# Second product, residual, row norm, transposes and router of the last graph transition, interleaved in five pieces

**Profile.** One profiled execution on the slowest core, in us unless ns is written; L12 is line 12 of the kernel. 1 busy time (PEld: TensorE's weight loads), 2 busy tenths in 40 slices (PEclk: granted clock), 3 DMA queues, 4 the chain that ended last, 5 costly groups with the idle time before them and its releaser, 6 DMA issues. The chain is left out here.

```text
span 2677.3 us, 52353 instructions
## 1 busy us (share of the span) xinstructions
PE 2329.0 (87%) x14280; PEld 1945.8 (73%) x14281; DVE 1485.2 (55%) x5131; ACT 1087.5 (41%) x2320; POOL 1277.9 (48%) x1191
## 2 busy tenths in 40 slices
PE   2379999998997899999899779888899999999997
PEld 1356666666665566666666559788899999999997
DVE  7365665656654665566565482655534555554543
ACT  3442333333325333233333236444455444444443
POOL 3636666666660576666666420576201232323322
PEclk9999999999998899999999985999899999999999
DMA  6287777777787676667666670233103333333322
GB/s 142 59 241 225 222 213 224 213 213 223 208 255 246 199 203 192 194 191 199 194 196 196 192 183 0 85 97 90 29 20 84 74 76 75 76 75 59 63 44 36
DMA packets 194170, 388.66 MB, mean 145 GB/s; under 512 B 32654, under 2 KB 116416, under 8 KB 193129
## 3 DMA queue, kind: packets, MB, share of 16 engines
q0 software_dynamic: 100960, 266.28, 37.9%
q1 hardware_dynamic: 66022, 88.45, 11.5%
q10 hardware_dynamic: 27042, 32.60, 3.9%
HBM read 299.71 MB, written 87.41 MB: 145 GB/s over the span
## 5 line engine op out<-in xcount | busy, mean ns | idle before, releaser
L577 POOL DMA_INDIRECT gathered_parts<-table,gnn x900 | 861.3, 957 | 543.2 <-issue 366.5
L1027 PE MATMUL PS<-parts,counts 125*125 125x512 f32 x2500 | 691.1, 404 | 37.0 <-ACT counts L753 37.0
L1027 PEld LDWEIGHTS PS<-parts,counts 125*125 125x125 f32 x2500 | 465.0, 189 | 153.4 <-issue 31.9
L753 ACT CAST counts<-PS 125x500 fp32r<-125x500 f32 (+1 forms) x650 | 350.4, 601 | 361.1 <-PE PS L987 356.5
L1015 PE MATMUL PS<-gathered_parts,slot_hot 128*125 128x512 f32 x900 | 400.0, 449 | 31.1 <-DVE slot_hot L1383 25.2
L655 POOL DMA_INDIRECT out<-H,TOKEN x104 | 186.3, 1791 | 451.7 <-DVE TOKEN L1630 418.8
L1383 DVE TENSOR_SCALAR slot_hot<-gnn 128x125 fp32r<-128x125 f32 x900 | 243.6, 302 | 268.0 <-PE PS L1015 266.2
L1377 DVE TENSOR_SCALAR window_hot<-iota_keys,gnn 128x250 f16<-128x250 f16 x1250 | 367.2, 297 | 7.6 <-issue 6.5
L1378 DVE TENSOR_SCALAR low_hot<-iota_low,gnn 128x128 f16<-128x128 f16 x1250 | 333.0, 267 | 0.0
L1166 PE MATMUL PS<-weight,slot_gelu_parts 128*128 128x256 f32 x2496 | 311.8, 284 | 8.5 <-DVE slot_gelu_parts L1612 8.5
L1166 PEld LDWEIGHTS PS<-weight,slot_gelu_parts 128*128 128x128 f32 x2496 | 302.1, 190 | 10.4 <-DVE slot_gelu_parts L1612 10.4
(11 more groups left out here) (217 smaller groups left out, 2563.1 us busy)
## 6 DMA issues: line engine op xcount, KB each, us to landing
table<-parts SPq DMA_DIRECT2D x50, 448.0 KB
gathered_parts<-table,gnn POOLq DMA_INDIRECT x900
H<-slots SPq DMA_DIRECT2D x51, 265.0 KB, 2.8
slots<-gnn ACTq DMA_DIRECT2D x48, 265.0 KB
z<-gnn SPq DMA_DIRECT2D x100, 125.0 KB, 3.4
loaded<-in_w1p ACTq DMA_DIRECT2D x7, 1024.0 KB, 5.1
loaded<-in_w2p ACTq DMA_DIRECT2D x7, 1024.0 KB, 9.3
z_tiles<-z SPq DMA_DIRECT2D x4, 1500.0 KB, 13.5
```

What stands on the lines that cost most here:

```text
L577: nc.gpsimd.indirect_dma_start(out=GATHERED[:, q % RING, k % PER, :].bitcast(F32), out_offset=None, in_=tables[layer], in_offset=bass.Indi ...
L753: nc.scalar.copy(A32[0:NODE, :, 2 * WIN * p:2 * WIN * p + wide * WIN].rearrange("q h (w d) -> q h w d", d=WIN), count_psum[p % 4][0:NODE, ...
L1027: nc.tensor.matmul(sum_psum[0], A32[0:NODE, h, :], H2[0:NODE, h, :], start=h == 0, stop=False)
```

**Old kernel.**

| | us |
|---|---|
| median of 3 runs | 2678.57 (2674.29 to 2684.7) |
| the profiled execution, time | 2679.05 |
| its span | 2677.3 |
| TensorE (PE) busy | 2329.0 (87%) |
| VectorE (DVE) busy | 1485.2 (55%) |
| ScalarE (ACT) busy | 1087.5 (41%) |
| GpSimd (POOL) busy | 1277.9 (48%) |
| mean granted TensorE clock | 0.964 |

**Task.**

```python
def _gin_conv(x, src, dst, n, W1, b1, gamma, beta, W2, b2):
    agg = jax.ops.segment_sum(x[src], dst, num_segments=n)
    h = x + agg
    h = jax.nn.relu(_batchnorm(h @ W1 + b1, gamma, beta))
    return jax.nn.relu(h @ W2 + b2)                  # @ W2: the second product

x = x + gnn(_layernorm(x))                           # two such convolutions
t = _layernorm(x)                                    # the row norm
rw = softmax(t @ Wr)                                 # the router, 8 experts
x = x + gelu(t @ W1s + b1s) @ W2s + b2s + routed(t)  # top 2 experts of each row
```

**Patch.** In the second layer the second product of piece g, with residual, statistics and moments, is now followed on every engine by the row norm, transposes and router of piece g-1; after the last piece come the router pieces 3 and 4. The pieces are 4, 4, 6, 6 and 5 chunks instead of 2, 4, 6, 6 and 7, for both layers. The features lie by chunk, so that a chunk of them covers exactly its own two tiles of `z`. The transposed rows have buffers of their own (`RT2`), in the place of `SUMT` and `ZT`. Row statistics follow the residual of the same chunk instead of that of the chunk before.

```diff
-ZPIECE = (0, 2, 6, 12, 18, CHUNKS)
+ZPIECE = (0, 4, 8, 14, 20, CHUNKS)
...
-        feat = FT[:, :].rearrange("p (k n) -> p k n", k=KD)
+        feats = FT[:, :].rearrange("p (c k n) -> p c k n", c=CHUNKS, k=KD)
...
+        TURNED_AT = room(words=2 * KD * CH)
+        SUMT, ZT = [[cut(GNN, TURNED_AT + (2 * j + i) * KD * NODE, [KD, NODE]) for i in range(2)] for j in range(2)]
+        RT2 = [cut(GNN, TURNED_AT + p * KD * CH, [KD, CH]) for p in range(2)]
...
 # ScalarE
+            def keep_turned2(c, p):
+                act.wait_ge(turned2, c + 1)
+                wait_count(act, feat2, c - 1)
+                nc.scalar.copy(RT2[p], turn_psum[p]).then_inc(half2, 1)
+
+            def turn_rows(c, p):
+                normalise(c + 1, 1 - p, staged2)
+                keep_turned2(c, p)
+
+            def normalise_piece(g):
+                act.wait_ge(moments_mid, g + 1)
+                start, stop = ZPIECE[g], ZPIECE[g + 1]
+                t = slice(2 * start, 2 * stop)
+                nc.scalar.activation(LN[:, 0, t], MV[:, t, 1], ACT.Sqrt, bias=EPST[0:NODE]).then_inc(ln2_std, 1)
+                act.wait_ge(ln2_ready, g + 1)
+                normalise(start, 0, staged2)
+                chunks(act, turn_rows, start, stop - 1)
+                keep_turned2(stop - 1, (stop - 1) % 2)
...
                         act.wait_ge(z_in[g], 32)
                         chunks(act, relu_norm, ZPIECE[g], ZPIECE[g + 1])
+                        if g:
+                            normalise_piece(g - 1)
+                if layer == 1:
+                    normalise_piece(len(ZPIECE) - 2)
...
 # TensorE
+            def route_piece(g):
+                start, stop = ZPIECE[g], ZPIECE[g + 1]
+                turn2(start, 0)
+                chunks(pe, router, start, stop - 1)
+                logits(stop - 1, (stop - 1) % 2)
...
-                chunks(pe, second_product)
+                if layer == 0:
+                    chunks(pe, second_product)
+                    continue
+                for g in range(len(ZPIECE) - 1):
+                    chunks(pe, second_product, ZPIECE[g], ZPIECE[g + 1])
+                    if g == 0:
+                        pe.wait_ge(ffn_small_in, 32)
+                    else:
+                        route_piece(g - 1)
+                route_piece(len(ZPIECE) - 2)
...
 # VectorE
                     if layer == 1:
-                        if not (isinstance(c, int) and c == 0):
-                            row_stats(c - 1)
                         dve.wait_ge(y_taken, c + base + 1)
                         v.scalar_tensor_tensor(out=X[:, ds(2 * c, 2), :], in0=TMP[:, p, :, :], scalar=0.0,
                                                in1=X[:, ds(2 * c, 2), :], op0=ALU.max, op1=ALU.add)\
                             .then_inc(x2_ready, 1)
+                        row_stats(c)
...
+                def route_piece(g):
+                    t = slice(2 * ZPIECE[g], 2 * ZPIECE[g + 1])
+                    layer_norm_scale(ln2_std, ln2_ready, g + 1, t)
+                    chunks(dve, route_in, ZPIECE[g], ZPIECE[g + 1])
...
                         dve.wait_ge(x_back[g], 32)
                         chunks(dve, take_y, ZPIECE[g], ZPIECE[g + 1])
-                    row_stats(CHUNKS - 1)
+                        dve.wait_ge(x2_stats, 2 * ZPIECE[g + 1])
+                        row_moments(moments_mid, slice(2 * ZPIECE[g], 2 * ZPIECE[g + 1]))
+                        if g:
+                            route_piece(g - 1)
+                    route_piece(len(ZPIECE) - 2)
```

More of the change, by code:

```diff
@@ L94, in build, with feat_chunk, feat_part @@
         FT_AT = nc.sbuf_base - 4 * KD * N
-        feat = FT[:, :].rearrange("p (k n) -> p k n", k=KD)
+        feats = FT[:, :].rearrange("p (c k n) -> p c k n", c=CHUNKS, k=KD)
+        def feat_chunk(c):
+            return feats[:, ds(c, 1), :, :].rearrange("p o k n -> p (o k) n")
+        def feat_part(c, k):
+            return feats[:, ds(c, 1), k, :].rearrange("p o n -> p (o n)")
         WORDS, FEAT_WORDS = 4 * KD * F, 2 * KD * BLOCK
@@ L142, in build @@
         SUM = [gnn(D)[0:NODE] for i in range(2)]
-        SUMT = [gnn(KD, NODE) for i in range(2)]
-        ZT = [gnn(KD, NODE) for i in range(2)]
+        TURNED_AT = room(words=2 * KD * CH)
+        SUMT, ZT = [[cut(GNN, TURNED_AT + (2 * j + i) * KD * NODE, [KD, NODE]) for i in range(2)] for j in range(2)]
+        RT2 = [cut(GNN, TURNED_AT + p * KD * CH, [KD, CH]) for p in range(2)]
         IOTAK = gnn_as("iota_keys", (KEYS,), F16, KEYS // 2)
@@ L601, in first_parts @@
                     pool.wait_ge(hidden, NF // 2 * c)
-                nc.gpsimd.tensor_copy(SHARED_FEAT[:, 0, :, :], feat[:, :, CH * c:CH * (c + 1)]).then_inc(first_high, 1)
+                nc.gpsimd.tensor_copy(SHARED_FEAT[:, 0, :, :], feat_chunk(c)).then_inc(first_high, 1)
                 pool.wait_ge(first_high, c + 1)
-                nc.gpsimd.tensor_tensor(SHARED_FEAT[:, 1, :, :], feat[:, :, CH * c:CH * (c + 1)],
+                nc.gpsimd.tensor_tensor(SHARED_FEAT[:, 1, :, :], feat_chunk(c),
                                         SHARED_FEAT[:, 0, :, :].bitcast(F32), ALU.subtract).then_inc(first_feat, 1)
@@ L686, in keep_turned0 @@
                 act.wait_ge(turned0, c + 1)
-                nc.scalar.copy(feat[:, :, ds(CH * c, CH)], turn_psum[p]).then_inc(feat0, 1)
+                nc.scalar.copy(feat_chunk(c), turn_psum[p]).then_inc(feat0, 1)
             def normalise0(c, p):
@@ L710, in stage_h0 @@
                 for k in range(KD):
-                    nc.scalar.activation(RT[p][:, k, :], feat[:, k, ds(CH * c, CH)], ACT.Identity,
+                    nc.scalar.activation(RT[p][:, k, :], feat_part(c, k), ACT.Identity,
                                          scale=BN[:, 3, k, 0:1], bias=BN[:, 5, k, 0:1]).then_inc(h0_staged, 1)
@@ L950, in _, with logits, turn2, router @@
             chunks(pe, turn_back)
+            def logits(c, p):
+                pe.wait_ge(half2, c + 1)
+                wait_count(pe, logit_kept, c - 1)
+                for i in range(2):
+                    for k in range(KD):
+                        t = nc.tensor.matmul(logit_psum[p][:, i, :], RT2[p][:, k, i * NODE:(i + 1) * NODE],
+                                             WR[:, k, :], start=k == 0, stop=k == KD - 1)
+                t.then_inc(logit_done, 1)
+            def turn2(c, p):
+                turn(c, p, staged2, turned2, (half2, 1), 2)
+            def router(c, p):
+                turn2(c + 1, 1 - p)
+                logits(c, p)
+            def route_piece(g):
[3 more added lines that the diff above has]
+                logits(stop - 1, (stop - 1) % 2)
             pe.wait_ge(gnnw_in, 16 * 4)
@@ L1287, in count0 @@
                 for k in range(KD):
-                    v.bn_stats(BNSTAT[:, k, ds(c, 1), :], feat[:, k, ds(CH * c, CH)].unsqueeze(1))\
+                    v.bn_stats(BNSTAT[:, k, ds(c, 1), :], feat_part(c, k).unsqueeze(1))\
                         .then_inc(bn0_counted, 1)
@@ L1453, in take_y, with route_in @@
                             .then_inc(x2_ready, 1)
+                        row_stats(c)
+                def route_in(c, p):
+                    dve.wait_ge(logit_done, c + 1)
+                    v.tensor_copy(feat_chunk(c), RT2[p]).then_inc(feat2, 1)
+                    v.tensor_copy(LOGIT[:, ds(2 * c, 2), :], logit_psum[p]).then_inc(logit_kept, 1)
+                def route_piece(g):
+                    t = slice(2 * ZPIECE[g], 2 * ZPIECE[g + 1])
+                    layer_norm_scale(ln2_std, ln2_ready, g + 1, t)
+                    chunks(dve, route_in, ZPIECE[g], ZPIECE[g + 1])
                 if layer == 0:
@@ L1461, in _ @@
                         chunks(dve, take_y, ZPIECE[g], ZPIECE[g + 1])
-                    row_stats(CHUNKS - 1)
[L1465 to L1475, removed]
+                        dve.wait_ge(x2_stats, 2 * ZPIECE[g + 1])
[3 more added lines that the diff above has]
+                    route_piece(len(ZPIECE) - 2)
+            dve.wait_ge(ln2_ready, len(ZPIECE) - 1)
             dve.wait_ge(logit_kept, CHUNKS)
@@ L1560, in feat_parts @@
                 dve.wait_ge(hidden, NF // 2 * c)
-                v.tensor_copy(SHARED_FEAT[:, 0, :, :], feat[:, :, ds(CH * c, CH)]).then_inc(feat_high, 1)
+                v.tensor_copy(SHARED_FEAT[:, 0, :, :], feat_chunk(c)).then_inc(feat_high, 1)
                 dve.wait_ge(feat_high, c - 1)
-                v.tensor_tensor(SHARED_FEAT[:, 1, :, :], feat[:, :, ds(CH * c, CH)],
+                v.tensor_tensor(SHARED_FEAT[:, 1, :, :], feat_chunk(c),
                                 SHARED_FEAT[:, 0, :, :].bitcast(F32), ALU.subtract).then_inc(shared_feat, 1)
```

**After the run.** Slower: a run takes 0.94% more time than it did.

The changed kernel takes 2704.53 us (median of 4 runs, 2701.3 to 2708.57), the kernel before 2679.53 us beside it: 1.0094 times as long, 95% interval 1.007 to 1.0118, or 25 us more.

A forecast was written before the change was run, and what follows sets the result against it. VectorE and load waits were taken to bound the second product, TensorE at half clock the router; minus 17 plus 36 gave near 19 us, taken as 15 for overlap with loads: 2693 us, range 2676 to 2708.

The forecast's parts named there:

- The seams: Second layer, switches between second product and router: refilling VectorE, ScalarE and TensorE in turn, plus 22 us, and returns, plus 6.
- four more starts of the router chain: From first moments to first router product, 5.4 us through three engines, paid five times instead of once: plus 22 us.
- three returns: Back to the second product after a router piece: first chunk 3.9 us, half of it new, plus 6 us, some hidden.
- Hidden seams: Some switches between product and router overlap the loads, so the sum near 19 us is taken as 15.
- The filled waits: Router pieces put into the second product's waits for loaded x can win the 13 us of waits.
- The weight split: Residual additions stretched from 0.68 to 3.74 us while GpSimd splits weights: perhaps 4 of 7 us won.
- The order of the statistics: Second product: row statistics now wait for the addition just ahead, an estimated 0.2 us a chunk, plus 5 us.
- The larger first piece: Four chunks instead of two in the first piece delay both layers' starts: plus 3 us.
- The clock: TensorE in the router pieces: idles at each seam, so its clock, 0.50 of full speed, isn't expected to recover.
- The strongest way to the other side: Products between keep TensorE at full speed: router chunks 2.35 to about 1.75 us, 15 us less; with hidden seams 2672 us.

**Why the prediction was right or wrong.**

The forecast was 2693 us, slower, between 2676 and 2708; 2704.5 us were measured, 25 us slower where 14 were forecast. The side was right, and so was its reason: switching between product and router costs more than the filled waits give. Two steps were wrong: what GpSimd's split of the weights would do, and that seams would hide behind the loads. A seam is what a switch costs until the chain of engines is full again.

The main cause of the slowdown is the interleaving itself, in as many as five pieces. The changed kernel with all products ahead of one router piece, and all else as changed, took 19.1 us less in the stage of product and router (138.8 against 157.9 us) and 14.8 us less in all (2689.8 against 2704.5). The split costs nearly the same in both (11.6 and 11.2 us), so this pair isolates the interleaving. The second cause is the new order of the row statistics. With it alone undone the kernel took 2693.2 us, 11.4 less, but only 5.5 us of that are the product parts (58.4 to 52.9 us); most of the rest is that the split then fell on a router piece, where it cost 5.4 us, and not on the moments, where it had cost 11.6. With both undone the kernel took 2679.9 us, 1.0001 times the kernel before (0.9989 to 1.0014). The stage goes from 157.9 over 138.8 to 128.8 us by these two edits, and the kernel before has 131.7; the 10.0 us of the second step again hold a change in the split's cost, from 11.2 to 7.9.

- **The seams: right in kind, near in sum, and not in parts.** Forecast were 22 us for four more starts of the router chain, 5.4 each, and 6 us for three returns. The traces have 4.6 us for more moments and scales (without the collision told below) and 9.6 us for refilling the chain of row norm, transpose, copy and router, 14 for the starts, or 3.6 each: the 5.4 us up to the first router product hold work that the chunks need anyway, and only what comes on top of it counts. The three returns took 8.6 us: together 23 against 28. That the two misses offset each other is luck. The returns are dear since the router leaves TensorE at the lower clock: the first product after the second return took 3.8 us at 0.50, while the same eight matmuls take 1.99 at full clock, so up to 1.8 us of a return are the clock (an estimate from these two rows).
- **Hidden seams: wrong, 4 us.** The sum was 19 us and was taken down to 15, since some seams would overlap the loads. The waits for the loads had been credited in full already, so this counted them twice; and the changed kernel's trace has no wait for x in which a seam could hide.
- **The filled waits: the waits right, the reason hollow.** The 13 us of waits for x and the first products did vanish. But the run without interleaving had next to none either: a chunk of 2.34 us in place of 1.85 is slower than the load, and with the old order of statistics the new pieces left 1.8 us of wait for x. The interleaving was paid for and filled next to nothing that the rest of the change hadn't already filled.
- **The weight split: wrong in sign, 8 us.** GpSimd's split stretched VectorE's residual additions by 7.2 us before, and 4 of these were to be saved, with no price for what the split would stretch instead. All of the additions were freed of it, but it met the moments of the third piece: operations on 12 columns that take 0.17 us took up to 4.41, and the 1.5 us chain took 13.1, plus 11.6 us. That is 4.4 us more than before, not 4 less. With the split held back the same chain took 1.4 us. The interleaving isn't needed for it: without interleaving, with the slow chunk kept, the moments under the split took 11.6 us instead of 0.8, and where the split lands depends on timing.
- **The order of the statistics: right in size, 5 us against 5.5, and partly by luck.** Forecast were 0.2 us a chunk; in the looped chunks it was 0.49 (2.34 less 1.85), as both the addition and the statistics wait for the instruction just ahead, and not one of them. Of the 12 us that this would make in 25 chunks only 5.5 came back when the order alone was undone: the quicker chunks then wait for TensorE at the second chunk after each return (1.12, 0.92 and 1.03 us), and each piece's start and end cost time as well.
- **The larger first piece: 3 us forecast.** From the batch norm's statistics to the first addition of the second layer took 11.0 us before and 11.7 after; the same transition of the first layer got 1.2 to 1.5 us longer. Near 2 us.
- **The clock: the outcome right, the reason not shown.** The router pieces still run at 0.50 of full speed (1.2 GHz), although the product pieces between reach 1.00. The strongest way to the other side rested on a faster clock there, and didn't come. The reason given was that TensorE idles at each seam. But with all products ahead of one router piece, and no seam inside it, TensorE was busy 10.00 of 10 us and stood at 0.50 as well (1620 to 1630 and 1650 to 1660 us), so whether the seams matter to it stays open.

The misses by size: 8 us for the collision and 4 for the hidden seams make 12, near the 11 us between forecast and result. The seams were forecast 5 us too dear in sum, and against these 5 stand 6.6 us that the forecast didn't have: with the order of the statistics undone the product parts took 52.9 us, where 25 chunks of 1.85 make 46.3. That these two nearly cancel is luck. The slower chunk and the larger first piece were within 1 us or so.

Not settled: how much of the collision could be had back. The stage got 6.9 us shorter with the split moved, the kernel's time not measurably (2703.6 us, 1.0052 to 1.0115 of the kernel before).

**What to carry to other kernels.**

Before interleaving two stages that pass through the same engines in order, count the switches and price each from the timeline: one fill of the chain on the way in (here 2.4 us over the steady pace, and some 1.5 us of moments) and one on the way out (3 us). That must be less than the waits that are really left once the rest of the change is in, so measure the other parts without the interleaving first. Put dependent instructions of one engine a chunk apart: statistics straight behind the addition they read made a looped chunk 0.49 us longer. And when an edit moves work in time, look where a neighbour's long operation now falls: GpSimd's split cost between 4 and 12 us in these kernels, by place alone, and that was half of what one experiment seemed to gain.

**What the hardware showed that was not expected.**

An operation on a few columns can be stretched to the length of a neighbour on GpSimd. Which operations are stretched and which aren't stands side by side in the timeline of the kernel without interleaving and with the statistics behind:

```profile
1595.38 9.84 POOL L599 TENSOR_TENSOR shared_weight<-H,shared_weight 128x2048 fp32r<-128x2048 f32 x2
1595.88 0.68 DVE L1471 TENSOR_TENSOR TMP<-PS,ROWS 125x512 f32<-125x512 f32 x1
1596.49 0.73 DVE L1465 BATCH_NORM_STATS2 LNSTAT<-X 125x6 f32<-125x256 f32 x2
1597.14 3.73 DVE L1480 SCALAR_TENSOR_TENSOR X<-TMP,X 125x512 f32<-125x512 f32 x1
```

During one and the same split, the addition that reads PSUM and one tensor in SBUF takes its usual 0.68 us, the statistics with one input in SBUF their usual 0.73, and the addition with both inputs in SBUF 3.73 instead of 0.67, until 1600.87, shortly after the first of the two GpSimd operations (4.9 us each) has ended. The moments of the changed kernel, with both inputs in SBUF, go the same way. The Trainium skill, page "SBUF — State Buffer", section "Who interferes with whom", says: "A DVE instruction with two SBUF inputs contends with a GpSimd instruction that reads SBUF". By that rule and that section's exclusive lock the length of the VectorE operation doesn't matter; the trace agrees, with 4.41 us for 12 columns. The same section names copies among the operations that can take the shared ports; the trace agrees there with the copies of 3.54 and 4.63 us.

TensorE can be busy all the time and keep the lower clock: in the changed kernel's router piece from 1633 to 1646 us it was busy 13.00 of 13 us at 0.50, and it came from an idle seam of 7 us. Without interleaving it was busy without a gap through the router and still at 0.50, 10.00 of 10 us, from 1650 to 1660 us. The first product behind a router piece then starts at 0.50 too.
